# New instruction orders on four engines, with gate and up products as separate jobs, in a ViT block with mixture of experts

**Trace summary.** The page is one execution under the profiler, slowest core; times in us unless marked ns, Lnnn a source line. Parts: engine busy times, 40 slices in busy tenths (PEclk is TensorE's granted clock), DMA queues, the critical chain, the costliest instruction groups (busy, mean ns, idle before and its releaser), DMA issues.

```text
span 411.0 us, 9536 instructions
## 1 busy us (share of the span) xinstructions
PE 378.3 (92%) x3980; PEld 322.9 (79%) x3980; DVE 237.0 (58%) x454; ACT 147.7 (36%) x255; POOL 208.5 (51%) x196
## 2 busy tenths in 40 slices
PE   4989978879785878999999999999999999999996
PEld 3868766657664766978888888888888888888886
DVE  0655347645763676684665646655557465564654
ACT  1313324245461333343433424343433343342321
POOL 2687436873573442336646635645563653653331
PEclk9999999988968899999999999999999999999999
DMA  8940101102111150003111202220210000000011
GB/s 255 347 114 0 54 5 29 42 18 78 29 30 51 29 180 1 2 0 79 30 48 51 79 26 51 53 53 26 67 63 1 2 1 2 0 2 0 2 38 66
DMA packets 10863, 20.57 MB, mean 50 GB/s; under 512 B 1338, under 2 KB 3140, under 8 KB 10692
## 3 DMA queue, kind: packets, MB, share of 16 engines
q1 hardware_dynamic: 10820, 19.96, 16.0%
HBM read 18.91 MB, written 1.05 MB: 49 GB/s over the span
## 4 chain that ended last, share of the span: by engine, by line
PE 88%; DVE 5%; issue 4%; ACT 1%; DMA 1%; POOL 0%; DVEq 0%; SPq 0%; POOLq 0%
PE bank L412 12%; PE bank L413 11%; PE bank L414 11%; PE bank L493 6%; PE scores L412 6%; PE scores L413 5%; PE scores L414 5%; PE bank L446 5%; PE bank L448 4%; PE bank L447 4%; PE scores L447 3%; PE scores L446 3%; PE scores L448 3%; PE scores L554 3%; PE scores L568 2%
## 5 line engine op out<-in xcount | busy, mean ns | idle before, releaser
L772 POOL TENSOR_TENSOR halves<-first,halves 128x512 fp32r<-128x512 f32 x63 | 82.1, 1304 | 128.2 <-ACT halves L700 111.1
L694 ACT ACTIVATE first<-first 128x512 f32<-128x512 f32 x64 | 40.5, 633 | 146.0 <-DVE first L924 146.0
L924 DVE TENSOR_SCALAR first<-bank,bias 128x512 f32<-128x512 f32 x40 | 30.0, 750 | 66.1 <-PE bank L414 66.1
L412 PE MATMUL bank<-xh,whi 128*128 128x512 f32 x160 | 65.1, 407 | 3.0 <-issue 3.0
L762 POOL TENSOR_TENSOR wlo<-raw,whi 128x512 fp32r<-128x512 f32 x48 | 61.8, 1291 | 8.0 <-ACT whi L679 8.0
L413 PE MATMUL bank<-xl,whi 128*128 128x512 f32 x160 | 63.7, 398 | 0.0
L414 PE MATMUL bank<-xh,wlo 128*128 128x512 f32 x160 | 63.3, 396 | 0.0
L700 ACT CAST halves<-first 128x512 fp32r<-128x512 f32 x64 | 39.6, 619 | 31.9 <-DVE first L937 23.8
L937 DVE SCALAR_TENSOR_TENSOR first<-first 128x512 f32<-128x512 f32 x64 | 46.9, 733 | 0.1
L446 PE MATMUL bank<-whi,halves 128*128 128x256 f32 x152 | 43.8, 288 | 2.1 <-DVE h L917 2.1
L447 PE MATMUL bank<-wlo,halves 128*128 128x256 f32 x152 | 43.4, 286 | 0.0
(11 more groups left out here) (142 smaller groups left out, 747.4 us busy)
## 6 DMA issues: line engine op xcount, KB each, us to landing
raw<-in_wffn SPq DMA_DIRECT2D x40, 256.0 KB, 2.7
raw<-in_x SPq DMA_DIRECT2D x8, 384.0 KB, 6.0
raw<-in_wffn SPq DMA_DIRECT2D x8, 260.0 KB, 2.7
raw<-in_wqkv SPq DMA_DIRECT2D x1, 1280.0 KB, 8.7
out<-h SPq DMA_DIRECT2D x8, 128.0 KB, 1.8
second<-in_wtok SPq DMA_DIRECT2D x2, 384.0 KB, 5.0
wo<-in_wo SPq DMA_DIRECT2D x1, 256.0 KB
pos<-in_pos SPq DMA_DIRECT2D x1, 128.0 KB, 5.9
```

The source lines that it names most:

```text
L412: nc.tensor.matmul(dst, wh, xhi, start=first, stop=False)
L694: nc.scalar.activation(swish[:, at % 2], gate[:, at % 2], ACT.Silu, scale=ALPHA)\
L772: nc.gpsimd.tensor_tensor(al[:, at % 4], act[:, at % 2], ah[:, at % 4].bitcast(F32), ALU.subtract).then_inc(al_ready, 1)
L924: nc.vector.tensor_scalar(gate[:, at % 2], gate_ps[buffer_of(at)], bias[e % 2][:, at % IC:at % IC + 1], LIMIT, ALU.add, ALU.min).then_inc( ...
```

**Timings so far.**

| what | us |
|---|---|
| median of 3 runs | 412.87 (411.71 to 413.05) |
| profiled execution, its time | 412.77 |
| profiled execution, its span | 411.0 |
| TensorE (PE) busy | 378.3 |
| VectorE (DVE), ScalarE (ACT), GpSimd (POOL) busy | 237.0, 147.7, 208.5 |
| PE not busy, 0 to 20 us | 5.3 |
| PE not busy, 20 to 160 us | 23.7 |
| PE not busy, 160 to 400 us | 0.0 |

**Reference program.**

```python
out = jnp.einsum('bnf,of->bno', p, W) + b + pos_emb            # patches -> tokens
...
qkv = jnp.einsum('btc,oc->bto', x, w_in)
...
att_num = jnp.exp(jnp.einsum('bhqd,bhkd->bhqk', q_rope, k_rope) * scale)
att_den = jnp.sum(jnp.exp(jnp.einsum('bhqd,bhkd->bhqk', q, k) * scale), axis=-1, keepdims=True)
...
y = jnp.einsum('btc,oc->bto', y, w_out)
h = y + x                                                       # then a layer norm
...
gate_up = jnp.einsum('nd,ejd->nej', x, gate_up_proj) + gate_up_proj_bias
gate, up = jnp.split(gate_up, 2, axis=-1)
gate = jnp.minimum(gate, SWIGLU_LIMIT)
up = jnp.clip(up, -SWIGLU_LIMIT, SWIGLU_LIMIT)
act = (up + 1.0) * gate * jax.nn.sigmoid(SWIGLU_ALPHA * gate)
out = jnp.einsum('nei,edi->ned', act, down_proj) + down_proj_bias
y = jnp.einsum('ned,ne->nd', out, combine.astype(out.dtype))
...
h = _L0_tok_ref(x, L0_tok_W, L0_tok_b, L0_tok_pos_emb)
h = h + _L0_attn_ref(_layernorm(h, axis=-1), ...)
h = h + _L0_ffn_ref(_layernorm(h, axis=-1), ...)
```

**Modification.** All four lists are written anew up to step 15 and the start of step 16; from there the pattern is as before. The job `gu` becomes two jobs, `ga` and `up`, which other jobs may stand between. The gate and up weights of an expert are laid out gate first, so that `ga` waits for the first two pieces of the split weights and `up` for the first four. A job that uses a `scores` bank from the ring waits besides for the exponentials of the earlier `scores` jobs, `v` waits for its own tile's transposed activations, and `mix` and `rT` wait for the ring banks that they write.

```diff
 def tensor_order():
...
-    order += [("scores", 4), ("x2T", 3), ("mix", 4), ("rT", 4), ("logits", 0), ("proj", 4), ("gu", 0)]
-    order += [("scores", 5), ("gu", 1), ("mix", 5), ("rT", 5), ("gu", 2), ("proj", 5), ("x2T", 4), ("lgT", 0)]
-    order += [("scores", 6), ("gu", 3), ("mix", 6), ("rT", 6), ("gu", 4), ("proj", 6), ("x2T", 5)]
-    order += [("scores", 7), ("dn", (0, 0)), ("mix", 7), ("rT", 7), ("dn", (0, 1)), ("proj", 7), ("x2T", 6)]
-    order += [("dn", (0, 2)), ("dn", (0, 3)), ("gu", 5), ("x2T", 7), ("gu", 6), ("logits", 1), ("gu", 7), ("cTf", 0)]
...
-    for p in range(15, STEPS):
-        order += [("gu", p), ("dn", p - LAG)]
-    return order + [("dn", p) for p in range(STEPS - LAG, STEPS)]
...
+        ("v", 6), ("scores", 4), ("x2T", 2), ("v", 7), ("x2T", 3), ("mix", 4), ("rT", 4), ("logits", 0), ("proj", 4),
+        ("scores", 5), ("ga", 0), ("up", 0), ("mix", 5), ("rT", 5), ("ga", 1), ("up", 1), ("ga", 2), ("x2T", 4),
+        ("lgT", 0), ("proj", 5), ("up", 2), ("scores", 6), ("ga", 3), ("up", 3), ("ga", 4), ("mix", 6), ("rT", 6),
+        ("x2T", 5), ("proj", 6), ("scores", 7), ("up", 4), ("ga", 5), ("mix", 7), ("rT", 7), ("dn", (0, 0)),
+        ("dn", (0, 1)), ("x2T", 6), ("proj", 7), ("up", 5), ("ga", 6), ("dn", (0, 2)), ("dn", (0, 3)), ("up", 6),
+        ("ga", 7), ("x2T", 7), ("up", 7), ("logits", 1), ("ga", 8), ("cTf", 0), ("lgT", 1), ("up", 8), ("dn", (1, 0)),
...
+    rest = [("dn", p) for p in range(WHOLE * IC, PREFIX - LAG)]
+    for p in range(PREFIX, STEPS):
+        rest += [("ga", p), ("up", p), ("dn", p - LAG)]
+    rest += [("dn", p) for p in range(STEPS - LAG, STEPS)]
+    return order + [job for job in rest if job not in order]
...
 def vector_order():
-    def step(p):
-        return [("g", p), ("m", p - 1), ("u", p)] if p else [("g", p), ("u", p)]
...
-    order += [("den", 6)] + step(3) + [("mix", 6), ("rank", 0), ("g", 4), ("proj", 6), ("m", 3), ("u", 4), ("x2T", 5)]
-    order += [("norm2", 6), ("den", 7), ("pick", 0), ("m", 4), ("mix", 7), ("take", (0, 0)), ("proj", 7), ("x2T", 6)]
...
+        ("m", 0), ("u", 1), ("g", 2), ("m", 1), ("lgT", 0), ("x2T", 4), ("proj", 5), ("u", 2), ("norm2", 5), ("g", 3),
+        ("den", 6), ("compare", 0), ("mix", 6), ("m", 2), ("u", 3), ("x2T", 5), ("proj", 6), ("g", 4), ("m", 3),
+        ("den", 7), ("u", 4), ("g", 5), ("norm2", 6), ("rank", 0), ("pick", 0), ("mix", 7), ("take", (0, 0)),
...
 def scalar_order():
-    def step(p):
-        return [("sil", p), ("ah", p - 1)] if p else [("sil", p)]
...
-    order += [("scores", 6), ("router", 0)] + pieces(1, 2) + step(3) + [("rT", 6)] + pieces(1, 3) + step(4) + [("x2T", 5)]
-    order += [("scores", 7)] + pieces(1, 4) + [("rT", 7), ("x2T", 6)] + pieces(1, 5) + [("sil", 5), ("ah", 4)]
...
+        ("split", (1, 4)), ("x2T", 4), ("ah", 0), ("sil", 2), ("ah", 1), ("scores", 6), ("sil", 3), ("rT", 6),
+        ("router", 0), ("x2T", 5), ("ah", 2), ("split", (1, 5)), ("scores", 7), ("ah", 3), ("rT", 7), ("sil", 4),
...
-    first_step = pe_order.index(("gu", 0))
+    first_step = pe_order.index(("ga", 0))
...
-    def mixes(job):
-        return sum(s[0] == "mix" for s in pe_order[0:pe_order.index(job)])
+    def count_before(kind, job):
+        return sum(s[0] == kind for s in pe_order[0:pe_order.index(job)])
...
-                    pe.wait_ge(y_ready, mixes(job))
+                    pe.wait_ge(exped, count_before("scores", job))
+                    pe.wait_ge(y_ready, count_before("mix", job))
+
+            def quiet(job, count):
+
+                for b, n in enumerate(held(job)[0:count]):
+                    if n:
+                        pe.wait_ge(free[RING + b], n)
...
-            def gate_up(p):
+            def gate_up(p, src):
                 m = p % IC
                 e, half = unit_of(p)
-                split_weights(p, GU_PIECES)
-                for src, ps in ((0, gate_ps), (1, up_ps)):
-                    if p == 0:
-                        pe.wait_ge(free[src], through_ring[src])
-                    else:
-                        pe.wait_ge((gate_done, up_done)[src], p if p <= PREFIX else p - 1)
-                    if p == PREFIX + 1:
-                        pe.wait_ge(free[RING + src], total[RING + src])
-                        pe.wait_ge(y_ready, NT)
-                    for c in range(DK):
-                        col = c * 2 * INNER + src * INNER + m * P
-                        last = split_product(ps[buffer_of(p)], whi[e % 2][:, col:col + P], wlo[e % 2][:, col:col + P],
-                                             xh[:, c, half * HALF:(half + 1) * HALF],
-                                             xl[:, c, half * HALF:(half + 1) * HALF], c == 0, c == DK - 1)
-                    last.then_inc(gu_ready, 1)
+                split_weights(p, (src + 1) * DK)
+                if p == 0:
+                    pe.wait_ge(free[src], through_ring[src])
+                else:
+                    pe.wait_ge((gate_done, up_done)[src], p if p <= PREFIX else p - 1)
+                if p == PREFIX + 1:
+                    pe.wait_ge(free[RING + src], total[RING + src])
+                    pe.wait_ge(y_ready, NT)
+                for c in range(DK):
+                    col = (src * DK + c) * INNER + m * P
+                    last = split_product((gate_ps, up_ps)[src][buffer_of(p)], whi[e % 2][:, col:col + P],
+                                         wlo[e % 2][:, col:col + P], xh[:, c, half * HALF:(half + 1) * HALF],
+                                         xl[:, c, half * HALF:(half + 1) * HALF], c == 0, c == DK - 1)
+                last.then_inc(gu_ready, 1)
...
                 elif kind == "v":
+                    taken(pe, ("x1T", at))
...
-                    for b, n in enumerate(held(job)):
-                        if n:
-                            pe.wait_ge(free[RING + b], n)
+                    quiet(job, 4)
...
                 elif kind == "mix":
                     pe.wait_ge(exped, at + 1)
                     taken(pe, ("v", at))
+                    quiet(job, 4)
...
                 elif kind == "rT":
                     pe.wait_ge(rden_ready, at + 1)
+                    quiet(job, DK)
...
-                elif kind == "gu":
-                    if at in (0, 2 * IC):
+                elif kind in ("ga", "up"):
+                    if kind == "ga" and at in (0, 2 * IC):
                         for t in range(at // (2 * IC) * TPH, at // (2 * IC) * TPH + TPH):
                             taken(pe, ("x2T", t))
-                    gate_up(at)
+                    gate_up(at, ("ga", "up").index(kind))
...
-    gu = np.asarray(L0_ffn_gate_up_proj).transpose(0, 2, 1).reshape(EXPERTS, DK, P, 2 * INNER).transpose(0, 2, 1, 3)
+    gu = np.asarray(L0_ffn_gate_up_proj).transpose(0, 2, 1).reshape(EXPERTS, DK, P, 2, INNER).transpose(0, 2, 3, 1, 4)
```

More of the change, by code:

```diff
@@ L63, in tensor_order @@
 def tensor_order():
[L64 to L69, removed]
@@ L70, in tensor_order @@
-    order += [("x2T", 0), ("proj", 2)] + chunk(1, 1, ("q",))
-    order += [("scores", 3)] + chunk(1, 1, ("qs",)) + [("mix", 3), ("rT", 3)] + chunk(1, 1, ("k",))
-    order += [("x2T", 1), ("proj", 3)] + chunk(1, 1, ("ks",)) + [("v", 6), ("x2T", 2), ("v", 7)]
-    order += [("scores", 4), ("x2T", 3), ("mix", 4), ("rT", 4), ("logits", 0), ("proj", 4), ("gu", 0)]
-    order += [("scores", 5), ("gu", 1), ("mix", 5), ("rT", 5), ("gu", 2), ("proj", 5), ("x2T", 4), ("lgT", 0)]
-    order += [("scores", 6), ("gu", 3), ("mix", 6), ("rT", 6), ("gu", 4), ("proj", 6), ("x2T", 5)]
@@ L76, in tensor_order @@
-    order += [("scores", 7), ("dn", (0, 0)), ("mix", 7), ("rT", 7), ("dn", (0, 1)), ("proj", 7), ("x2T", 6)]
-    order += [("dn", (0, 2)), ("dn", (0, 3)), ("gu", 5), ("x2T", 7), ("gu", 6), ("logits", 1), ("gu", 7), ("cTf", 0)]
-    order += [("gu", 8), ("lgT", 1), ("gu", 9)] + unit("dn", 1) + [("gu", 10), ("downb", 0), ("gu", 11), ("downb", 1)]
-    order += [("gu", 12), ("cTf", 1), ("gu", 13)] + unit("dn", 2) + [("downb", 2), ("gu", 14), ("downb", 3)]
-    for p in range(15, STEPS):
-        order += [("gu", p), ("dn", p - LAG)]
@@ L82, in tensor_order @@
-    return order + [("dn", p) for p in range(STEPS - LAG, STEPS)]
-def vector_order():
-    def step(p):
-        return [("g", p), ("m", p - 1), ("u", p)] if p else [("g", p), ("u", p)]
[L89 to L99, removed]
-    order += [("den", 6)] + step(3) + [("mix", 6), ("rank", 0), ("g", 4), ("proj", 6), ("m", 3), ("u", 4), ("x2T", 5)]
-    order += [("norm2", 6), ("den", 7), ("pick", 0), ("m", 4), ("mix", 7), ("take", (0, 0)), ("proj", 7), ("x2T", 6)]
[L102 to L109, removed]
@@ new lines, in tensor_order @@
+    order = [
+        ("tok", 0), ("tok", 1), ("tok", 2), ("x1T", 0), ("x1T", 1), ("tok", 3), ("x1T", 2), ("tok", 4), ("tok", 5),
+        ("x1T", 3), ("tok", 6), ("q", (0, 0)), ("qs", (0, 0)), ("k", (0, 0)), ("ks", (0, 0)), ("q", (0, 1)),
```

(52 more changed lines are left out.)

**Effect.**

| | before | after |
|---|---|---|
| median of the runs, us | 412.29 (411.32 to 413.05, 4 runs) | 400.42 (398.21 to 401.66, 4 runs) |
| profiled execution: time, span | 412.77, 411.0 | 398.21, 396.4 |
| PE busy | 378.3 | 374.5 |
| PE not busy, 20 to 160 us | 23.7 | 11.7 |
| PE not busy, 160 to 200 us | 0.0 | 0.9 |

What follows compares the result with a forecast made beforehand. TensorE was taken to bound the kernel: 412.9 us, less 7 of pauses and 1 from the clock, plus 1 of new waits, gave 405.9, predicted as 406 us, between 398 and 413.5, with chance 0.75 for faster.

Steps and rivals of the forecast that it cites:

- Only the first 160 us move: TensorE never pauses from 160 to 400 us, so only earlier time can shrink; gains there reach the end in full.
- Pauses of 7 us go, 1 us is new: Between 20 and 160 us, 7 of about 15 us of TensorE pauses behind other engines' lists go; new waits cost 1.
- about 8 us stand: TensorE pauses without a releaser in the profile, such as 3.0 us before a gate product, were expected to remain.
- The wait before the last scores job: TensorE's 3.82 us wait on the sixth transposed tile's low part; putting that tile's jobs ahead of an expert step removes it.
- The 3.5 us before the logits' bank: TensorE's 3.5 us wait for that bank goes, because a projection and half an expert step now stand between the jobs.
- 1 us from the clock: From 80 to 140 us the low clock costs up to 10 us; fewer pauses win 1 us of it back.
- The way to a slower time: TensorE waits for a late multiply or weight split at two expert steps, 3 to 4 us each; clock drops; about 416.

**Why the prediction was right in its direction and too small in its size.**

**The cause.** Most of the gain comes from the new order of the first expert steps, between about 100 and 145 us. With the new lists only from the sixth scores job on, the kernel took 402.5 us against 412.7, some 10 us of the 12; with them only up to there it took 408.5. In that stretch three things now hold together: gate and up products stand singly between the attention jobs and cover what VectorE and ScalarE do meanwhile; the second expert's weights are split earlier on ScalarE and GpSimd; and a gate product starts on two split pieces instead of four. With the new lists but every gate and up product side by side on TensorE the kernel took 409.4 us, so the larger part needs the separate jobs; the other engines' lists no longer fitted them there, and the two effects were not told apart. One gate product put back behind the next scores job cost about 2.6 us, and the wait for four pieces put back about 3.4 us. Both prices are rough, because the intervals overlap slightly with the new kernel's. The earlier split was not tried alone.

**Only the first 160 us move: right.** From 180 us on TensorE is busy without a pause in both kernels, until some 4 us before the end. One pause of 0.9 us at 171 us is new.

**Pauses of 7 us go, 1 us is new: mis-sized.** The pauses between 20 and 160 us went from 23.7 to 11.7 us, 12 us less where I counted 6. The prediction let about 8 us stand because the profile named no releaser, and this step failed: 8.2 us were called issue besides the wait before the last scores job, and 4.5 us are called so afterwards, 3.7 less. The largest of these pauses, 3.0 us before a gate product, was no property of TensorE: GpSimd had finished the product's fourth weight piece 0.1 us before it started, and the change both makes that piece earlier and waits for less. With the wait for four pieces put back alone, 2.28 us of pause came back at this product. Of the 4.5 us, 1.5 end 0.1 us after a job of VectorE. The other pauses fell from 15.5 to 7.2 us, 8.3 less, where I counted 7 to go and 1 to come. A pause without a named releaser has to be checked against all that the job waits for.

**The wait before the last scores job: the mechanism right, the reason incomplete.** It went from 3.8 to 0.7 us, and still ends on the low part of the sixth transposed tile. But the place of that tile was not the remedy that I took it for. Moved ahead alone, in the old lists, it cut this pause to 0.8 us and held up the weight split behind it. TensorE's pauses in sum stayed the same (32.4 us against 32.7), its clock from 140 to 160 us fell to 0.84, and the kernel took 415.3 us against 412.7. An engine takes its list in order, so moving one job up moves another down. The Trainium skill, PSUM — Partial Sum Buffer, section Engine vs sequencer instructions, calls the queues of ScalarE, VectorE and GpSimd strict FIFO; the traces agree, as the weight piece, behind the tile's copy, then came 3.0 us later.

**The 3.5 us before the logits' bank: right.** It went as the prediction said, with a projection and an up product standing between the two jobs.

**1 us from the clock: mis-sized.** The same 3980 matmuls took 378.3 us before and 374.5 after. From 80 to 140 us the granted clock was 0.83 before; after, it was 0.91 from 80 to 100 us and full from 100 to 140 us, with a little lost earlier (0.94 from 40 to 60 us and 0.98 from 60 to 80, full before). A matmul on 512 columns followed the one before by 0.43 us at the lower clock (starts at 128.16 and 128.59 us before the change) and by 0.23 us at the higher one (150.15 and 150.38 us). The Trainium skill, TensorE: Matmul & The Clock Gate, section What's actually happening, names the two levels, 1.2 and 2.4 GHz; the trace agrees. So a pause removed can be worth more than its length, and one put back can cost more: with one gate product moved back, and also with the wait for four pieces put back, the clock from 120 to 140 us was 0.83 again.

**The way to a slower time: not seen.** Late multiplies did not hold TensorE at two steps. The new waits are of 0.2 to 1.9 us each; the longest, at 90 us, is for a normalized tile that GpSimd makes.

**What to carry to other kernels.**

Where engines run fixed lists, read for each pause of the busiest one all the producers of the job behind it, and name the one that ended last, also where the profile says issue; a single job moved ahead to mend one pause pushes back the next on the same lists. Cut the large independent products into halves, and place each half where another engine needs time; let each start on the part of its operands that is ready. Count a pause together with the clock that falls after it. The releaser that a profile names is a guess too: look in the program whether the job waits for it.

**What the runs showed of the hardware that was not expected.**

TensorE's clock fell after shorter pauses than I had looked for. In the kernel after, it was at half from about 58 us, behind a pause of 1.97 us, and from about 92 us, behind one of 1.88 us. The stretch before each also holds the many 32 x 32 matmuls of the attention. Stretches of 2.5 us show it (columns as before, the clock third from the end):

```profile
55.00:57.50 2.50, 0.51 (x33) 0.31 (x19) 1.24 (x5) 0.00 (x0) 0.97 (x2) 1.00 0.41 107
57.50:60.00 2.50, 2.50 (x6) 1.97 (x7) 0.00 (x0) 0.00 (x0) 1.51 (x2) 0.52 0.00 0
...
87.50:90.00 2.50, 0.82 (x7) 0.61 (x6) 2.08 (x7) 1.06 (x2) 1.72 (x2) 1.00 0.39 105
90.00:92.50 2.50, 2.31 (x133) 2.12 (x134) 0.42 (x1) 0.40 (x2) 2.50 (x4) 0.84 0.03 7
92.50:95.00 2.50, 2.50 (x7) 1.92 (x7) 0.42 (x1) 1.72 (x5) 2.27 (x3) 0.50 0.62 144
```

The pause at 57 us lies inside one mix job, between its 126th and 127th matmul, where the program waits for nothing. It stood at the same two matmuls in the four experiments' kernels that keep the new lists up to there, and lasted 2.5 to 3.1 us in their profiled executions against 1.97 here. So kernels that are the same up to that point differ by up to 1.1 us there. In the kernel before there were pauses inside mix jobs too. What causes them was not tried and stays open.
